# A graph network on one core: 6 of every 25 source rows of the attention layer by 0/1 products on TensorE instead of gathers

**Profiler page.** How to read it: one execution, slowest core, us unless ns; L and a number is a source line. 1 busy time by engine, 2 the same in 40 slices (tenths; PEclk the granted TensorE clock), 3 DMA queues, 4 the chain that set the end, 5 groups by cost and what they waited for, 6 DMA issues and landing times. The chain is left out here.

```text
span 16690.2 us, 115199 instructions
## 1 busy us (share of the span) xinstructions
PE 3799.2 (23%) x21331; PEld 3103.3 (19%) x21331; DVE 7430.2 (45%) x26360; ACT 2983.3 (18%) x11044; POOL 12372.3 (74%) x13021
## 2 busy tenths in 40 slices
PE   8111111111100000000000000000015777767764
PEld 7111111111000000000000000000014555555553
DVE  8433333333566666676522222222233444444443
ACT  0000000000444444444300000000001222222221
POOL 5777777777677777777777777777777777777776
PEclk6555555555555555555555555555556676676675
DMA  1111111111444444444311111111112222222221
GB/s 36 41 44 44 44 42 44 44 42 44 132 130 130 130 130 130 130 130 131 97 26 27 28 27 27 28 27 27 28 32 60 65 65 68 65 65 68 65 65 42
DMA packets 629737, 1084.02 MB, mean 65 GB/s; under 512 B 240403, under 2 KB 361272, under 8 KB 628897
## 3 DMA queue, kind: packets, MB, share of 16 engines
q0 software_dynamic: 466288, 676.48, 19.4%
q1 hardware_dynamic: 163242, 405.67, 6.8%
HBM read 789.74 MB, written 291.50 MB: 65 GB/s over the span
## 5 line engine op out<-in xcount | busy, mean ns | idle before, releaser
L171 POOL DMA_INDIRECT spln_rows<-spline_rows,spln_idx x3125 | 2991.4, 957 | 1023.9 <-issue 951.4
L171 POOL DMA_INDIRECT attn_rows<-att_rows,attn_idx x3125 | 2951.2, 944 | 971.5 <-issue 952.1
L171 POOL DMA_INDIRECT edge_mlp_rows<-mlp_rows,edge_mlp_idx x3125 | 2953.0, 945 | 952.3 <-issue 952.3
L171 POOL DMA_INDIRECT gcn_rows<-node_rows,gcn_idx x2825 | 2679.4, 948 | 861.3 <-issue 860.6
L1011 DVE TENSOR_TENSOR_SCAN gcn_running<-g_keep,gcn_running,gcn_rows 128x25 f32<-128x25 f32 x4000 | 717.7, 257 | 2256.3 <-DMA gcn_rows<-node_rows,gcn_idx 2256.3
L1289 DVE TENSOR_SCALAR attn_score<-attn_rows 128x25 f32<-128x25 f32 x125 | 25.1, 201 | 2753.5 <-DMA attn_rows<-att_rows,attn_idx 2753.5
L1526 DVE TENSOR_TENSOR edge_mlp_hid<-edge_mlp_hid_ps,edge_mlp_rows 128x320 f32<-128x320 f32 x625 | 294.1, 484 | 2083.3 <-PE edge_mlp_hid_ps L1471 1138.3
L1131 ACT ACTIVATE spln_half<-spln_rows,spln_coef 128x96 f32<-128x96 f32 x3125 | 1121.3, 359 | 0.0
L582 PE MATMUL gcn_counts<-gcn_hot 128*128 128x100 bf16 x3200 | 323.3, 274 | 3052.5 <-DVE gcn_hot L570 3052.5
L1131 ACT ACTIVATE spln_half_ps<-spln_rows,spln_coef 128x96 f32<-128x96 f32 x3125 | 1013.3, 324 | 0.0
L480 PE MATMUL carry_ps<-g_ident,carry_tail_max 128*33 128x128 f32 x1 | 0.4, 426 | 4071.8 <-DVE carry_tail_max L501 4071.8
(11 more groups left out here) (304 smaller groups left out, 10858.9 us busy)
## 6 DMA issues: line engine op xcount, KB each, us to landing
run<-attn_running SPq DMA_DIRECT2D x125, 425.0 KB, 2.5
fill_rows<-gcn_zero_slot SPq DMA_DIRECT2D x125, 400.0 KB
run<-gcn_running SPq DMA_DIRECT2D x125, 400.0 KB, 2.4
spln_rows<-spline_rows,spln_idx POOLq DMA_INDIRECT x3125, 2.8
run<-spln_running SPq DMA_DIRECT2D x125, 400.0 KB
attn_rows<-att_rows,attn_idx POOLq DMA_INDIRECT x3125, 2.4
edge_mlp_first_rows<-fill_rows SPq DMA_DIRECT2D x125, 400.0 KB, 4.4
edge_mlp_attr<-in_edge_attr SPq DMA_DIRECT2D x125, 400.0 KB, 5.1
```

Source lines behind the costliest of these rows:

```text
L171: pool.indirect_dma_start(rows[:, b, t, :], None, table, bass.IndirectOffsetOnAxis(ap=idx[:, b, t:t + 1], axis=0)).then_inc(gathered[b], 16)
```

**Starting point.**

- time, median of 3 runs: 16687.97 us (16686.24 to 16691.02)
- profiled execution: time, span: 16691.98 us, 16690.2 us
- POOL (GpSimd) busy: 12372.3 us, 74% of the span
- DVE (VectorE) busy: 7430.2 us, 45%
- PE (TensorE) busy: 3799.2 us, 23%
- ACT (ScalarE) busy: 2983.3 us, 18%
- gathers of the attention layer: 3125, busy 2951.2 us
- memory traffic: 1084.02 MB, mean 65 GB/s
- granted TensorE clock, mean: 0.553 of full speed

**Task.**

```python
    def _L2_gnn_ref(feat, src, dst, w1_W, w1_b, w2_W, w2_b, a):
        import jax, jax.numpy as jnp
        import numpy as np
        N_NODES = 12500
        N_EDGES = 200000
        IN_FEAT = 32
        OUT_FEAT = 32

        def _gna_forward(feat, src, dst, w1_W, w1_b, w2_W, w2_b, a):
            n = feat.shape[0]
            h_src = feat[src]
            h_dst = feat[dst]
            dt = h_dst - h_src
            a_vec = a[0]
            aij = dt @ (w2_W.T @ a_vec) + jnp.dot(a_vec, w2_b)
            ss = h_src @ w2_W.T + w2_b
            m = jax.ops.segment_max(aij, dst, num_segments=n)
            aexp = jnp.exp(aij - m[dst])
            denom = jax.ops.segment_sum(aexp, dst, num_segments=n)
            alpha = aexp / denom[dst]
            res = jax.ops.segment_sum(alpha[:, None] * ss, dst, num_segments=n)
            out = res + feat @ w1_W.T + w1_b
            return out
        return _gna_forward(feat, src, dst, w1_W, w1_b, w2_W, w2_b, a)
...
    x = _layernorm(x + _L2_gnn_ref(x, src, dst, L2_gnn_w1_W, L2_gnn_w1_b, L2_gnn_w2_W, L2_gnn_w2_b, L2_gnn_a), axis=-1)
```

**Change tried.** For the last 6 columns of each slot no gather is issued. Instead the whole table is kept on chip as `[125 partitions, 4 blocks, 2 parts, 34 x 25]`: a node is a partition and block (one of 500 places) and one of 25 places inside. A value is split into a float32r part and the float32r remainder. The source numbers of these edges are turned once, in the first layer, into two digits and written to memory; for each slot SyncE spreads them over the partitions, in three units of two columns. ScalarE builds 0/1 matrices from them: a square of the difference to the partition's own number, then a Relu of 1 - 4 times it. TensorE adds, for each column and half of the features, 9 products of 400 or 450 columns in one PSUM bank: one that puts a very negative number on the 24 places not asked for, and 4 blocks x 2 parts of the table. VectorE takes the maximum over the 25 places into the slot's rows. Eight banks go around. A unit's 0/1 matrices have one buffer, so the next slot's are built after this slot's products of that unit.

```diff
+PICKED, PAIR = 6, 2
+UNITS = PICKED // PAIR
+BLOCKS, LOW = 4, 25
+FAR = -2.0 ** 127
...
-            for t in range(early if b == SLOTS - 1 else 0, tiles):
+            for t in range(early if b == SLOTS - 1 else 0, tiles - late):
                 pool.indirect_dma_start(
                     rows[:, b, t, :], None, table, bass.IndirectOffsetOnAxis(ap=idx[:, b, t:t + 1], axis=0)
                 ).then_inc(gathered[b], 16)
...
+def steps_back(at, ring, count):
+
+    if at >= ring:
+        return ring
+    return at + count - max(x for x in range(count) if x % ring == at % ring)
...
+class Picker:
+
+
+    def __init__(self, nc, stack, g, tag, width, banks, table=None):
+        m = Pools(nc, stack, f"{tag}_pick")
+        self.g, self.valid, self.banks = g, width, banks
+        width += width % 2
+        cut = width // 4 * 2
+        self.halves, self.width = (slice(0, cut), slice(cut, width)), width
+        self.table = table if table is not None else m.sb("table", [NP, BLOCKS, 2, width * LOW], F32R)
+        self.digit = m.sb("digit", [P, UNITS, 2, PAIR * P])
+        self.hot = m.sb("hot", [P, UNITS, BLOCKS + 1, PAIR * P], F32R)
+        self.own_i, self.own = m.sb("own_i", [P, BLOCKS + 1], I32), m.sb("own", [P, BLOCKS + 1])
+        self.far = m.sb("far", [NP, width - cut, LOW], F32R)
+        self.out = m.ps("out", [P, banks, 512])
+        (self.far_ok, self.own_in, self.own_ok, self.apart, self.made, self.picked, self.taken) = (
+            m.sem(n) for n in "far_ok own_in own_ok apart made picked taken".split())
+        self.digit_in = m.sems("digit_in", UNITS)
+
+    def part(self, k):
+
+        return self.table[:, :, k, :].rearrange("p b (f l) -> p b l f", l=LOW)
+
+    def constants(self, pool):
+        pool.iota(self.own_i[:, 0:BLOCKS], [[1, BLOCKS]], base=0, channel_multiplier=BLOCKS).then_inc(self.own_in, 1)
+        pool.iota(self.own_i[:, BLOCKS:], [[1, 1]], base=0, channel_multiplier=1).then_inc(self.own_in, 1)
+        pool.memset(self.far[:, :, :].bitcast(F32), 0.0).then_inc(self.far_ok, 1)
+        pool.wait_ge(self.far_ok, 1)
+        pool.memset(self.far[0:LOW].bitcast(F32), FAR).then_inc(self.far_ok, 1)
+        pool.wait_ge(self.far_ok, 2)
+        pool.affine_select(out=self.far[0:LOW], in_=self.far[0:LOW].bitcast(F32), compare_op=ALU.not_equal, fill=0.0,
+                           base=0, pattern=[[0, self.far.shape[1]], [-1, LOW]], channel_multiplier=1).then_inc(
+            self.far_ok, 1)
+
+    def own_numbers(self, dve):
+        dve.wait_ge(self.own_in, 2)
+        dve.tensor_scalar(self.own[:, :], self.own_i[:, :], -1.0, None, ALU.mult).then_inc(self.own_ok, 1)
+
+    def load_digits(self, sp, i, b):
+        n = i * SLOTS + b
+        for u in range(UNITS):
+            wait(sp, self.made, (n - 1) * UNITS + u + 1)
+            at = bass.ds(i * (SLOTS * PICKED) + b * PICKED + u * PAIR, PAIR)
+            for d in range(2):
+                row = self.g.digit_rows[d:d + 1, at, :].rearrange("d c e -> d (c e)")
+                sp.dma_start(self.digit[:, u, d, :], row.to_broadcast([P, PAIR * P])).then_inc(self.digit_in[u], 16)
+
+    def make(self, act, i, b):
+        n = i * SLOTS + b
+        for u in range(UNITS):
+            wait(act, self.digit_in[u], (n + 1) * 32)
+            wait(act, self.picked, 2 * ((n - 1) * PICKED + (u + 1) * PAIR))
+            for q in range(BLOCKS + 1):
+                act.activation(self.hot[:, u, q, :], self.digit[:, u, q // BLOCKS, :], ACT.Square,
+                               bias=self.own[:, q:q + 1]).then_inc(self.apart, 1)
+            wait(act, self.apart, (n * UNITS + u + 1) * (BLOCKS + 1))
+            act.activation(self.hot[:, u, :, :], self.hot[:, u, :, :], ACT.Relu, bias=1.0, scale=-4.0).then_inc(
+                self.made, 1)
+
+    def slot_of(self, b, c, h):
+
+        at = b * 2 * PICKED + 2 * c + h
...
+    def pick(self, pe, i, b):
+        total = SLOTS * 2 * PICKED
+        for c in range(PICKED):
+            u, edges = c // PAIR, slice(c % PAIR * P, c % PAIR * P + P)
+            if c % PAIR == 0:
+                wait(pe, self.made, (i * SLOTS + b) * UNITS + u + 1)
+            for h, of in enumerate(self.halves):
+                at, k = self.slot_of(b, c, h)
+                wait(pe, self.taken, i * total + at - steps_back(at, self.banks, total) + 1)
+                out = self.out[:, k, 0:(of.stop - of.start) * LOW]
+                pe.matmul(out, self.hot[0:NP, u, BLOCKS, edges],
+                          self.far[:, 0:of.stop - of.start, :].rearrange("p f l -> p (f l)"), start=True, stop=False)
+                for q in range(BLOCKS):
+                    for s in range(2):
+                        ins = pe.matmul(out, self.hot[0:NP, u, q, edges],
+                                        self.table[:, q, s, of.start * LOW:of.stop * LOW], start=False,
+                                        stop=(q, s) == (BLOCKS - 1, 1))
+                ins.then_inc(self.picked, 1)
+
+    def take(self, dve, rows, i, b, columns=range(0, 1000)):
+
+        total = SLOTS * 2 * PICKED
+        for c in range(PICKED):
+            if c not in columns:
+                continue
+            for h, of in enumerate(self.halves):
+                at, k = self.slot_of(b, c, h)
+                of = slice(of.start, min(of.stop, self.valid))
+                wait(dve, self.picked, i * total + at + 1)
+                dve.tensor_reduce(rows[:, b, T - PICKED + c, of], self.out[:, k, 0:(of.stop - of.start) * LOW].rearrange(
+                    "p (f l) -> p f l", l=LOW), AX.X, ALU.max).then_inc(self.taken, 1)
...
+def source_digits(dve, chain, g, spots):
+
+    def spot(digit):
+        return digit[:, 0:EPP].rearrange("p (s t) -> p s t", t=T)[:, :, T - PICKED:T]
+
+    wide = [P, LOOPS * SLOTS, PICKED]
+    blk, lowest = (x.rearrange("p (s c) -> p s c", c=PICKED) for x in (spots[:, 0, :], spots[:, 1, :]))
+    chain(dve.tensor_scalar(blk, spot(g.low), 0.5, 1.0 / LOW, ALU.add, ALU.mult))
+    chain(dve.tensor_scalar(blk, blk, -0.5, MAGIC, ALU.add, ALU.add))
+    chain(dve.tensor_scalar(blk, blk, -MAGIC, None, ALU.add))
+    chain(dve.scalar_tensor_tensor(lowest, blk, -float(LOW), spot(g.low), ALU.mult, ALU.add))
+    return dve.scalar_tensor_tensor(blk, spot(g.high), float(BLOCKS), blk, ALU.mult, ALU.add)
...
+        places = LOOPS * SLOTS * PICKED
+        spots = running[:, 0:2].rearrange("p b t f -> p (b t f)")[:, 0:2 * places].rearrange("p (d n) -> p d n", d=2)
+        spots_t = hot_high_t[:, 0:2 * PICKED, :].rearrange("p (d c) e -> p d c e", d=2)
+        spots_ok, spots_ps, spots_sb, spots_out = (m.sem(n) for n in "spots_ok spots_ps spots_sb spots_out".split())
+        spots_in = turn_ps[:, :, :].rearrange("p k n -> p (k n)")[:, 0:2 * PICKED * P]
...
+                def turn_spots():
+                    act.wait_ge(spots_ps, 1)
+                    act.activation(spots_t[:, :, :, :], spots_in.rearrange("p (d c e) -> p d c e", d=2, e=P),
+                                   ACT.Copy).then_inc(spots_sb, 1)
...
+                    if isinstance(i, int):
+                        turn_spots()
+                        act.wait_ge(spots_out, 16)
...
+                sp.wait_ge(spots_sb, 1)
+                sp.dma_start(g.digit_rows.rearrange("d (c p) e -> p d c e", p=NP),
+                             spots_t[:, :, :, :]).then_inc(spots_out, 16)
...
+                pe.wait_ge(spots_ok, 1)
+                for d in range(2):
+                    for c in range(PICKED):
+                        at = (d * PICKED + c) * P
+                        last = pe.transpose(spots_in[:, at:at + P], spots[:, d, c * NP:(c + 1) * NP], g.ident[:, :])
+                last.then_inc(spots_ps, 1)
+                pe.wait_ge(spots_sb, 1)
...
+                source_digits(dve, chain, g, spots).then_inc(spots_ok, 1)
                 digits(dve, chain, g.dst_f[:, 1:EPP + 1], g.high[:, 0:EPP], g.low[:, 0:EPP], g.pen)
...
+                dve.wait_ge(spots_ps, 1)
...
+        p = Picker(nc, stack, g, "attn", D + 1, 8)
+        whole = m.sb("whole", [NP, NJ, p.width])
+        by_low = whole[:, :, :].rearrange("p (b l) f -> p b l f", l=LOW)
+        whole_in, whole_ok, part_ok = m.sem("whole_in"), m.sem("whole_ok"), m.sem("part_ok")
 
         with nc.Block() as block:
             @block.scalar
             def _(act):
                 for b in range(SLOTS):
                     stage_ahead(act, g, idx, idx_ready, T, 0, b)
-
-                @repeat(act, LOOPS)
-                def _(i):
+                act.wait_ge(p.own_ok, 1)
+                p.make(act, 0, 0)
+
+                def slots(i, final=False):
                     for b in range(SLOTS):
-                        wait(act, gathered[b], (i + 1) * (16 * T))
+                        if b + 1 < SLOTS:
+                            p.make(act, i, b + 1)
+                        elif not final:
+                            p.make(act, i + 1, 0)
```

(58 more changed lines are left out.)

**Effect.** Faster: a run takes 5.2% less time than it did.

| | before | after |
|---|---|---|
| time, median | 16689.5 us | 15818.98 us (15813.95 to 15828.34) |
| ratio to before, 95% interval | | 0.9479 (0.9462 to 0.9495) |
| span of the profiled execution | 16690.2 us | 15818.3 us |
| attention layer, first gather to the end of the last | 3903.2 us | 3014.7 us |
| GpSimd idle from there to its next instruction | 14.1 us | 36.0 us |

871.9 us of the span are gone: 888.5 us between the first and the last gather of the layer, 21.9 us given back behind the last one, and 5.3 us elsewhere. The first gather starts at 8396.5 us before and at 8395.2 us after, so the preparation of the digits in the first layer costs nothing.

What follows compares the result with a forecast made beforehand. GpSimd's gather issue was taken to bound the attention layer. Slots at 24.1 us, 7.1 us less each, save 890 us in all, with table load and digits hidden or costing 10 us: 15,810 us, range 15,735 to 16,080 us.

Steps and rivals of the forecast that it cites:

- GpSimd bound the layer before: Attention layer before the change: GpSimd waits only for issue, 502.0 us for 402 gathers; VectorE's score waits for gathered rows.
- A floor of 23.7 us a slot: Attention layer: taking 6 of 25 gathers away saves 7.49 us a slot and leaves GpSimd 23.7 us a slot.
- The work of the three other engines: Per attention slot: VectorE 7 us more beside 9 us, ScalarE near 10 us, TensorE 19.1 us at 2.4 GHz.
- The clock rises to its high level: TensorE in the attention layer: mostly the high clock, 2.4 GHz, with a slow start after each wait for a bank.
- A ring of 22 to 25 us, 24.1 us a slot: Attention slots: TensorE, ScalarE and VectorE wait on each other in a closed chain, estimated 22 to 25 us; 24.1 us taken.
- Whether GpSimd or the ring sets the end: Attention layer: 24.1 us a slot taken, over GpSimd's floor of 23.7 us; 7.1 us less a slot than before.
- Gathers at 1.249 us each: GpSimd in the attention layer: each gather takes 1.249 us, so 25 in a slot take 31.2 us.
- The preparation of the digits and the load of the table hide, or cost 10 us: Digit preparation and node table load: both hide behind other work, or cost 10 us.
- The strongest case against: TensorE products at 0.92 ns a column or clock staying 1.2 GHz: 38.3 us a slot, about 17,570 us; slower 0.10.

**Why the prediction was right, and where steps of it were not.**

The forecast was 15,810 us and the kernel takes 15,819 us, 0.948 of before. The main cause is that GpSimd's gathers were the bound of the attention layer and 750 of its 3,125 are gone, at 1.249 us each: 937 us. With 19 gathers a slot, no products and zeros in their place the kernel took 15,748.9 us, and with the products made but all gathers back 16,701.3 us, as before. Of the 937 us, 48 us were lost to longer gathers and 22 us to a longer wait behind the last gather, and 5 us came from elsewhere: 872 us of the span. That the forecast came within 9 us is in part luck: 24.1 us a slot was a choice within an estimate of 22 to 25 us for a chain that runs another way than was said, and the longer gathers were not foreseen at all.

- **GpSimd bound the layer before: held.** It waited for nothing but issue, and VectorE for its rows.
- **A floor of 23.7 us a slot: held.** Without the products the slots measured 23.74 us.
- **The work of the three other engines: mostly held.** VectorE's maxima were forecast at 0.57 us each and took 0.581 us. The one-hots of a slot were forecast near 10 us on ScalarE and took 10.0 us. TensorE was forecast at 19.1 us a slot at 2.4 GHz, one column per cycle. It measured 0.456 ns a column: in the timeline two of the products that open a feature half of 450 columns, at full clock, with 18 products and 7,650 columns from one to the next, start 3.49 us apart. That makes 20.9 us a slot. The term was 9% too small. In the steady slots nothing hung on it, as TensorE stayed off the path there; in the first slot it did, as the last point below says.

```profile
8430.43 0.37 PE L262 MATMUL attn_pick_out<-attn_pick_far,attn_pick_hot 125*128 125x450 f32 x1
...
8433.92 0.37 PE L262 MATMUL attn_pick_out<-attn_pick_far,attn_pick_hot 125*128 125x450 f32 x1
```

- **The clock rises to its high level: held.** The granted clock was 0.97 over 500 us of the layer, 1.00 where TensorE never paused and 0.76 to 0.82 in the few us around its waits. The Trainium skill, TensorE: Matmul & The Clock Gate, section "What's actually happening", has an idle engine at 1.2 GHz and a steadily busy one at 2.4 GHz; the trace agrees, with 0.50 in the layer before, where TensorE does nothing, and 1.00 after where it never paused.
- **A ring of 22 to 25 us, 24.1 us a slot: the size held, most of its members did not.** The prediction had a closed chain of TensorE, ScalarE and VectorE: banks come free after the scans, the last one-hots follow the last products, the exponential stands behind the one-hots on ScalarE. The last of these held. The chain measured 24.1 us a slot, but it goes another way and not over TensorE: scans end, SyncE issues the next digits, and ScalarE starts on them 5 to 8 us behind the scans (6.2 on average); three units of one-hots take 10.1 us, the exponential behind them 0.3 us, multiply and scans 7.6 us. The step that was missed is SyncE's wait for the scans ahead of the digit loads. In 500 us ScalarE waited 276.3 us for digits and 2.4 us for products. With nearly half of TensorE's products left out the kernel took 15,813.1 us, no real change. With two squares more on ScalarE ahead of the exponential, 0.705 us a slot, it took 91 us more. With the digits issued one slot earlier the kernel took 15,782.8 us, and VectorE waited for gathers again.
- **Whether GpSimd or the ring sets the end: the prediction took the ring's 24.1 us over GpSimd's 23.7 us, and it is the ring, but by a hair.** In the layer GpSimd spans 3014.7 us and never stops, yet VectorE never waits for a gathered row. In the steady slots the ring takes 24.14 us and the 19 gathers, the long ones included, 24.05 us. Five slots of row buffers let GpSimd run ahead, and the multiply came 21 us behind a slot's last gather early and 31 us late in the layer. The time shows it only behind the last gather, where GpSimd waits 36.0 us in place of 14.1 us.
- **Gathers at 1.249 us each: missed by 1.6%.** They came to 1.269 us. Before, the multiply began in most slots 0.35 us into a gather, and the next gather began 0.90 us into it, when only 0.09 us of it were left. Now the slot follows the ring, the multiply drifts across the gathers' cadence, and a gather that begins while it runs ends only 0.82 us behind it: 100 gathers took over 1 us. Two of them, of 3.95 and 6.58 us, began under the split of the table and are 8.6 us of the 48. Moving the multiply of the kernel before later by three small VectorE operations, off the path by themselves, cost 74 us. The Trainium skill, SBUF — State Buffer, section "Who interferes with whom", has a VectorE instruction with two inputs from the on-chip memory contend with a GpSimd instruction that reads that memory; a gather's indices lie there, and the runs agree, though none of them tells reads from writes. The same section reports a probe in which such an instruction did not stall GpSimd's DMAs; here it did, by up to 0.8 us a gather, and the measurement decides.
- **The preparation of the digits and the load of the table hide, or cost 10 us: the first hid, the second did not.** The first gather starts 1.3 us earlier than before, so the digits hide. But table load, split and first products put the first multiply 24.4 us behind its slot's last gather, where it was 3.4 us before. Buffers hide that only if the slots behind it are fast enough to catch up, and the ring is not. The last multiply, ahead of which no further one-hots are built, still comes 25.1 us behind the last gather, where it came 3.2 us before: these are the 22 us. With the digits issued one slot earlier the multiply caught up within eight slots, and 14.0 us stood there. With nearly half of the products left out the first multiply was 13.0 us behind, and 16.9 us stood there.

The strongest case against, products at 0.92 ns a column or a clock that stays low, did not come: 0.456 ns and 0.97. Its 17,570 us go by the low clock; at 0.92 ns a column the 45,900 columns of a slot would have taken 42.2 us and not 38.3 us.

**What to carry to other kernels.**

When work moves off a bound engine, draw the ring of what replaces it as the instruction streams have it, with the in-order engines that only pass a wait on: here SyncE's wait for the scans ahead of the next loads, and the one-hots ahead of the exponential on ScalarE. An engine without a gap need not be the bound: look who waits for it, and at how the distance to its consumer develops over the layer. A late start hides in buffers only where the slots behind it have time to spare. An operation on an idle engine can still cost time by where it falls in the cadence of the bound one.

**What was not expected of the hardware.**

- A gather issued on GpSimd while VectorE runs a 128x800 multiply ends 0.82 us behind the multiply's end, so it takes up to 1.76 us and not 0.944 us. Those that began within the first 0.04 us of the multiply took 0.94 us, the earliest held one began 0.05 us into it. The scans of 128x25, which read two tiles too but are short, 33 of them in 5.9 us, left the gathers that began under them at 0.95 us on average. The maxima of 0.58 us out of PSUM, some 12 a slot, left gathers at 0.948 us.
- A float32r product of 400 or 450 columns with 125 rows costs 0.456 ns a column at full clock. The Trainium skill, TensorE: Matmul & The Clock Gate, section "Back-to-back issue gap", gives columns over 2.4 GHz plus 2.5 ns as the gap of the isolated product. By that 450 columns are 190 ns, an estimate; here they are 205 ns, in a stream of products that each load their weights, and the measurement decides.
